# A fused attention and FP4 feed-forward layer on one core: the feed-forward stage rebuilt

## The chip, the cores and the metric

The kernel runs on one core of a Trainium2 chip. A core has a matrix engine (TensorE, PE in the profile), a vector engine (VectorE, DVE), an engine for activation functions (ScalarE, ACT), a general one (GpSimd, POOL) and a queue engine (SyncE, SP) that issues the DMAs. Each runs its own instructions in their written order; they meet only at semaphores. The time is the device time of one execution in microseconds. About half a per cent is what a measurement of this kernel can tell from no change.

## The reference

One transformer layer on 2048 tokens of 128 channels: causal attention with 16 heads of 64 and a relative bias, a layer norm, a gated feed-forward network whose inputs and weights are rounded to a 4-bit float grid in blocks of 16 (with one scale a block), and a second layer norm.

```python
x = _layernorm(x + attention(x, Wq, Wk, Wv, Wp, bp, rel_table))
# attention: softmax(q k / 8 + bias, causal) v for each head, all heads @ Wp + bp
def fp4_quant_dequant(x):
    xb = x.reshape(shape[:-1] + (shape[-1] // 16, 16))
    scale = jnp.maximum(jnp.max(jnp.abs(xb), -1, keepdims=True) / 6.0, 1e-12)
    idx = jnp.searchsorted(_MID, jnp.abs(xb / scale))
    return (_GRID[idx] * jnp.sign(xb) * scale).reshape(shape)
def fp4_linear(x, w):
    return jnp.einsum('bsk,nk->bsn', fp4_quant_dequant(x), fp4_quant_dequant(w))
h = jax.nn.silu(fp4_linear(x, w_gate)) * fp4_linear(x, w_up)      # 352 wide
x = _layernorm(x + fp4_linear(h, w_down))
```

## The kernel before, in words

After a start of some 45 us the 16 heads run one after the other, each in 20 slots (`slot`, L612). A slot handles one group of up to 1024 columns of keys by queries: TensorE computes the scores (`scores`, L431), VectorE adds the bias to those near the diagonal (`add_bands`, L514), ScalarE takes the exponential (`exps`) and rounds it to 16 bits (`prob_high`), GpSimd computes what that rounding lost (`prob_low`, L561), and four slots later TensorE multiplies with the values (`weigh`, L445). Between these, TensorE and VectorE compute the row maxima of the next head (`max_fill`, `max_reduce`), projections, and small moves, in the places that the tables `ODD_USES` and `EVEN_USES` give. The order on every engine is thus written out slot by slot; there is no scheduler.

`beside_last_head` (L660) puts work of the feed-forward stage beside the last head: the 20 steps that round the weights (`fp4_step`, the first ten over 768 columns, the other ten over 352), one step behind each slot on VectorE, the product of the first 512 tokens with Wp (`attend`, L685), and the turning of the weights (`turn_weights`).

Then comes the tail, in four chunks of 512 tokens. For each: `attend` multiplies all heads with Wp, the product is copied (`keep_y`) and turned (`turn_y`), VectorE adds the residual (L1174), computes the norm (`norm`, L1149: statistics, then on ScalarE a square root, then subtract and multiply at L1162), rounds x to the grid (L1177 to L1182: scales, divide, four steps of rounding, multiply), TensorE turns it and multiplies with the gate and up weights (L1021, L1022), ScalarE takes silu, VectorE multiplies and computes scales, GpSimd divides (L772), VectorE and GpSimd round (the four steps of L782, L784 and L785; in the last two each engine takes one of the two halves of 704 columns), GpSimd multiplies by the scale (L788), TensorE turns and multiplies with the down weights (L1067), and VectorE adds the residual (L1193) and normalises again. The rounding adds and subtracts 1.5 x 2^22 times a power of two: L782 cuts out the exponent, L784 clamps it from below and scales it, the two of L785 add and subtract. The tail's loops (L1039 on TensorE, L957 on ScalarE, L1167 on VectorE, L881 on GpSimd) run over the chunks in step.

## Time and profile before

| | us |
|---|---|
| median of 3 runs (lowest, highest) | 909.84 (907.87, 912.06) |
| the profiled execution | 910.25 |
| its span, first to last instruction | 908.4 |
| busy: PE, DVE, ACT, POOL | 790.4, 737.0, 639.5, 659.3 |
| head 7, and the last head | 42.99, 42.91 |
| from VectorE's first feed-forward instruction to the end | 126.93 |

The span is what the trace covers; the execution's time is 1.85 us longer. Busy times of engines overlap, so they don't add up. A matmul's row is longer than the distance to the next, since matmuls are pipelined: the work of TensorE is read from a run of them, first start to last end. A float32 matmul appears as two records. Line numbers below are those of the kernel before, except in the order rows of the changed kernel.

### The profile page before, as it was taken

How to read it: one execution, taken by the hardware profiler on the slowest of the kernel's cores; microseconds unless marked ns; L12 is line 12 of the kernel's file. 1: busy time of each engine (PE TensorE's matmuls, PEld its weight loads, DVE VectorE, ACT ScalarE, POOL GpSimd, SP SyncE). 2: the span in 40 equal slices, each digit the busy share in tenths (PEclk: the TensorE clock that was granted, in tenths of full speed). 3: DMA queues.
4: the chain of work that ended last, by engine and by line, in shares of the span. 5: the costliest groups of instructions: out<-in, count | busy, mean ns of one | idle time of the engine just before them, and what ended most of it. 6: DMA issues, size and time to landing. Idle time of an engine off the chain costs nothing.

```text
span 908.4 us, 27620 instructions
## 1 busy us (share of the span) xinstructions
PE 790.4 (87%) x11063; PEld 621.6 (68%) x11063; DVE 737.0 (81%) x1641; ACT 639.5 (70%) x814; POOL 659.3 (73%) x413
## 2 busy tenths in 40 slices
PE   3578999999999999999999999999999979767463
PEld 2336778777877787778777877787878867434343
DVE  4797788888888888888888888888888896488874
ACT  3347788888888888888888888888888887322220
POOL 4326788889787988798879887978798999133242
PEclk8599999999999999999999999999999999999775
DMA  8321121212212121213030303040303000000000
GB/s 253 94 77 46 40 60 44 57 40 61 61 38 50 51 74 26 68 32 90 10 82 17 98 3 97 3 99 1 99 2 95 3 1 3 1 0 1 12 12 24
DMA packets 65529, 43.72 MB, mean 48 GB/s; under 512 B 42652, under 2 KB 52860, under 8 KB 65404
## 3 DMA queue, kind: packets, MB, share of 16 engines
q1 hardware_dynamic: 64176, 41.35, 17.6%
q8 instruction: 91, 1.49, 0.7%
q10 hardware_dynamic: 1228, 0.59, 0.2%
q14 instruction: 34, 0.28, 0.1%
HBM read 7.16 MB, written 1.08 MB: 9 GB/s over the span
## 4 chain that ended last, share of the span: by engine, by line
PE 60%; DVE 30%; issue 6%; ACT 1%; POOL 1%; SPq 1%; DMA 0%; DVEq 0%; ACTq 0%; POOLq 0%
PE max_scores L407 10%; DVE max_parts L583 9%; PE scoresT L441 9%; PE scoresT L442 9%; PE out_acc L463 6%; PE out_acc L468 6%; PE out_acc L466 6%; PE misc L381 4%; PE misc L391 2%; DVE qk_lo L570 2%; DVE score_operands L508 2%; PE misc L427 2%; DVE out_pair L604 2%; DVE probs L785 1%; PE misc L476 1%
## 5 line engine op out<-in xcount | busy, mean ns | idle before, releaser
L564 POOL TENSOR_TENSOR probs_parts<-probs,probs_parts 128x1024 f16<-128x1024 f32 (+1 forms) x320 | 586.0, 1852 | 137.3 <-ACT probs_parts L543 137.1
L583 DVE TENSOR_REDUCE max_parts<-max_scores 128x1 f32<-128x512 f32 (+2 forms) x576 | 370.0, 656 | 50.8 <-PE max_scores L407 33.2
L536 ACT ACTIVATE probs<-scoresT 128x1024 f32<-128x1024 f32 (+1 forms) x320 | 286.4, 895 | 135.0 <-DVE scoresT L525 64.6
L543 ACT ACTIVATE probs_parts<-probs 128x1024 f16<-128x1024 f32 (+1 forms) x320 | 295.6, 924 | 0.0
L441 PE MATMUL scoresT<-score_operands 128*128 128x256 f16 (+1 forms) x1152 | 262.7, 267 | 3.2 <-DVE score_operands L508 1.8
L442 PE MATMUL scoresT<-score_operands 128*128 128x256 f16 (+1 forms) x1152 | 256.0, 267 | 0.0
L463 PE MATMUL out_acc<-v_head,probs_parts 128*128 128x65 f16 x2176 | 236.1, 193 | 7.3 <-DVE out_pair L604 3.5
L466 PE MATMUL out_acc<-v_head,probs_parts 128*128 128x65 f16 x2176 | 236.3, 193 | 0.0
L468 PE MATMUL out_acc<-v_head,probs_parts 128*128 128x64 f16 x2176 | 235.8, 194 | 0.0
L463 PEld LDWEIGHTS out_acc<-v_head,probs_parts 128*128 128x128 f16 x2176 | 205.7, 98 | 27.8 <-issue 12.5
L407 PE MATMUL max_scores<-score_operands 128*128 128x512 f16 (+3 forms) x640 | 215.1, 349 | 11.1 <-DVE max_parts L583 10.6
L466 PEld LDWEIGHTS out_acc<-v_head,probs_parts 128*128 128x128 f16 x2176 | 205.1, 97 | 13.7 <-issue 0.3
L468 PEld LDWEIGHTS out_acc<-v_head,probs_parts 128*128 128x128 f16 x2176 | 205.3, 97 | 0.0
L442 PEld LDWEIGHTS scoresT<-score_operands 128*128 128x128 f16 x1152 | 112.6, 98 | 26.4 <-issue 2.0
L441 PEld LDWEIGHTS scoresT<-score_operands 128*128 128x128 f16 x1152 | 112.6, 98 | 22.3 <-issue 3.1
L407 PEld LDWEIGHTS max_scores<-score_operands 128*128 128x128 f16 x640 | 62.8, 99 | 30.3 <-issue 26.1
L525 DVE TENSOR_TENSOR scoresT<-scoresT,bias_keys 128x288 f32<-128x288 f32 x128 | 58.6, 458 | 1.2 <-PE scoresT L442 0.7
L381 PE MATMUL misc<-x_parts,w_parts 128*128 128x512 f16 x180 | 49.6, 384 | 9.4 <-DVE v_then_out L501 7.8
L412 PE MATMUL max_scores<-bias_max,idb 128*128 128x144 bf16 (+1 forms) x256 | 52.8, 226 | 0.0
L604 DVE SCALAR_TENSOR_TENSOR out_pair<-out_acc,scales,rden 128x128 f32<-128x128 f32 x128 | 45.0, 351 | 4.8 <-DVE rden L600 0.3
L508 DVE CAST score_operands<-misc 64x512 f16<-64x512 f32 x64 | 44.5, 695 | 3.3 <-PE misc L427 1.4
L484 ACT ACTIVATE qk_hi<-misc,scales 128x512 f16<-128x512 f32 x61 | 41.7, 684 | 7.3 <-PE misc L381 7.3
(155 smaller groups left out, 765.8 us busy)
## 6 DMA issues: line engine op xcount, KB each, us to landing
v_head<-v_then_out SPq DMA_DIRECT2D x16, 520.0 KB, 4.9
score_operands<-qk_hi SPq DMA_DIRECT2D x32, 256.0 KB, 3.3
score_operands<-qk_hi SPq DMA_DIRECT2D x64, 128.0 KB, 3.1
score_operands<-qk_lo SPq DMA_DIRECT2D x64, 128.0 KB, 2.9
probs<-band_scratch SPq DMA_DIRECT2D x1, 1152.0 KB, 6.9
probs_parts<-band_scratch SPq DMA_DIRECT2D x1, 1152.0 KB, 9.9
x_tokens<-in_L_attn_x_dram SPq DMA_DIRECT2D x4, 256.0 KB, 4.0
out_dram<-probs SPq DMA_DIRECT2D x4, 256.0 KB, 2.2
```

The costliest lines, as they stand in the source:

```text
L381: last = pe.matmul(misc[:, 0:512], w16[:, p, a, :], x16[:, b, cols], start=(n == 0), stop=(n == 2))
L407: last = pe.matmul(bank[:, col:col + keys], ma[p][:, t * P:t * P + P], sa[p][:, key:key + keys], start=True, stop=not (own or beside))
L441: pe.matmul(o, sa[p][:, keys], ma[p][:, q0:q0 + w], start=True, stop=False)
L442: last = pe.matmul(o, sc[p][:, keys], mb[p][:, q0:q0 + w], start=False, stop=True)
L463: pe.matmul(o, ph[b][:, col + P * n:col + P * n + P], v_hi1, start=start, stop=False, skip_group_check=True)
L466: pe.matmul(o, pl[b][:, col + P * n:col + P * n + P], v_hi1, start=False, stop=end, skip_group_check=True)
L468: last = pe.matmul(o[:, 0:D], ph[b][:, col + P * n:col + P * n + P], v_low, start=False, stop=end, skip_group_check=True)
L536: act.activation(pr[:, g % NR, 0:n], st[g % 2][:, 0:n], ACT.Exp, scale=exp_scale).then_inc(exp_done, 1)
L543: act.activation(ph[g % 4][:, 0:n], pr[:, g % NR, 0:n], ACT.Copy).then_inc(hi_done, 1)
L564: pool.tensor_tensor(pl[g % 4][:, 0:n], pr[:, g % NR, 0:n], ph[g % 4][:, 0:n], ALU.subtract).then_inc(lo_done, 1)
L583: v.tensor_reduce(dst, src, AX.X, ALU.max).then_inc(mx_reduced, 1)
L604: v.scalar_tensor_tensor(on[:, 2 * c:2 * c + 2, D * (h % 2):D * (h % 2) + D], o[:, :, 0:D], un_v, rden[:].rearrange("p (a o) -> p a o", o= ...
```

## The change

The work is the same; where it is done and in which order is new.

- The 20 steps that round the weights move from the last head to heads 3, 7, 9, 11 and 13, behind the slots that `QUANT_AT` names.
- The first chunk's attention product, norm and rounding of x (`attend`, `stats_x`, `root`, `centre`, `norm_x`, `scale_x`, `clamp_x`, `round_x`, `turn_x`) and the turning of the weights stand in the last head, at the slots in `beside_heads`.
- `attend` takes the heads' outputs as the stationary operand and Wp as the moving one, so that its result needs no turning; the residual is added by four more matmuls with the identity. `keep_y`, `turn_y` and the additions of VectorE are gone, and so is the last addition: `project_down` has one more matmul a tile for it.
- Subtract and multiply of the norms go to ScalarE, as one activation a tile with scale and bias, read from PSUM; VectorE gets a small `centre` for the bias.
- The two steps of exponent and clamp (L782, L784) become two activations, Abs and Relu, on ScalarE; add and subtract (L785) become two scalar_tensor_tensor instructions on VectorE. The half that GpSimd had in L785 comes back to VectorE.
- x after the turn, the output and the norms' small tiles have two buffers, and hidden tiles are turned, copied and multiplied one by one, not in pairs.
- The tail on every engine is a written-out list of calls instead of loops.

```diff
-PEEL = 7
+QUANT_AT = {(3, 4): 0, (3, 6): 1, (3, 9): 2, (3, 12): 3, (3, 17): 4, (7, 4): 5, (7, 9): 6, (7, 17): 7, (9, 9): 8, (9, 17): 9,
...
+        hqt = of[:, 0:12 * P].rearrange("p (t n) -> p t n", t=4)
+        hid, hq, qa, qb = (of[:, 12 * P + 4 * I * n:12 * P + 4 * I * (n + 1)] for n in range(4))
+        y_out = [of[:, 7168:7680], of[:, 7680:8192]]
+        spent = bias_keys[:].rearrange("p h c -> p (h c)")
+        wb, xa, xbb, xq = spent[:, 0:6 * C], spent[:, 0:512], spent[:, 512:1024], spent[:, 1024:1536]
+        spent_max = bias_max[:].rearrange("p h c -> p (h c)").bitcast(F32)
+        xqt = [spent_max[:, 0:512], spent_max[:, 512:1024]]
...
+        def quantise(v, n):
+
+            part, step = divmod(n, 10)
+            w = wraw[:, 0:6 * C] if part == 0 else wraw[:, 6 * C:6 * C + I]
+            if n == 0:
+                v.wait_ge(t_in, 16 * 7)
+            else:
+                v.wait_ge(wquant, n)
+            fp4_step(v, w, w, w, wb, 6 * C if part == 0 else I, step).then_inc(wquant, 1)
...
+        def attend(pe, c, first, end):
+
+            if first == 0:
+                if c:
+                    pe.wait_ge(xn_rd, c)
+                else:
+                    pe.wait_ge(mx_reduced, H * NM)
+            for k in range(first, end):
+                pe.wait_ge(tr_done, NC4 * k + c + 1)
+                for t in range(4):
+                    a = 512 * c + P * t
+                    pe.matmul(bank_a[:, P * t:P * t + P], ot(k)[:, a:a + P], wp_sb[:, k, :], start=(k == t == 0), stop=False,
+                              skip_group_check=True)
+            if end == H // 2:
...
+                    last = pe.matmul(bank_a[:, P * t:P * t + P], id32[:], xb[:, 4 * c + t, :], start=False, stop=True,
+                                     skip_group_check=True)
+                last.then_inc(att_ready, 1)
...
+        def silu(act, c, t):
+            act.wait_ge(gu_ps, 4 * c + t + 1)
+            if c:
+                act.wait_ge(ha_rd, 2 * c - 1 + t // 2)
+            act.activation(hid[:, I * t:I * t + I], st[t % 2][:, 0:I], ACT.Silu).then_inc(silu_rd, 1)
...
+        def stats(v, c, bank, ready, s):
+
+            v.wait_ge(ready, c + 1)
+            for n in range(4):
+                last = v.bn_stats(bn[:, s + n, :], bank[:, P * n:P * n + P])
+            link(v, last)
+            for n in range(4):
+                last = v.bn_aggr(mv[:, s + n, :], bn[:, s + n, :])
+            link(v, last)
+            link(v, v.tensor_scalar(ve[:, s:s + 4], mv[:, s:s + 4, 1], EPS, None, ALU.add))
+            v.reciprocal(ve[:, s:s + 4], ve[:, s:s + 4]).then_inc(var_rd, 1)
...
+        def root(act, b, s):
+            act.wait_ge(var_rd, b + 1)
+            act.activation(rstd[:, s:s + 4], ve[:, s:s + 4], ACT.Sqrt).then_inc(std_rd, 1)
+
+        def centre(v, b, s):
+            v.wait_ge(std_rd, b + 1)
+            v.scalar_tensor_tensor(shift[:, s:s + 4], mv[:, s:s + 4, 0], -1.0, rstd[:, s:s + 4], ALU.mult, ALU.mult).then_inc(shift_rd, 1)
+
+        def norm_x(act, b, c):
+            act.wait_ge(shift_rd, b + 1)
+            for t in range(4):
+                last = act.activation(xb[:, 4 * c + t, :], bank_a[:, P * t:P * t + P], ACT.Identity, bias=shift[:, t:t + 1],
+                                      scale=rstd[:, t:t + 1])
+            last.then_inc(xn_rd, 1)
+
+        def norm_z(act, b, c):
+            act.wait_ge(shift_rd, b + 1)
+            if c > 1:
+                act.wait_ge(out_sems[c - 2], 16)
+            for t in range(4):
+                last = act.activation(y_out[c % 2][:, P * t:P * t + P], ov[:, P * t:P * t + P], ACT.Identity,
+                                      bias=shift[:, 4 + t:5 + t], scale=rstd[:, 4 + t:5 + t])
+            last.then_inc(zn_rd, 1)
+
+        def magic_add(v, a, b):
+
+            return v.scalar_tensor_tensor(a, b, ROUND, a, ALU.add, ALU.add)
+
+        def magic_sub(v, a, b):
+            return v.scalar_tensor_tensor(a, a, ROUND, b, ALU.subtract, ALU.subtract)
...
+        def clamp_x(act, c):
+            act.wait_ge(xa_rd, c + 1)
+            if c == 0:
+                act.wait_ge(consts, FLOOR_SET)
+            act.activation(xbb, xa, ACT.Abs, scale=2.0 ** 22).then_inc(x_abs, 1)
+            act.wait_ge(x_abs, c + 1)
+            act.activation(xbb, xbb, ACT.Relu, bias=floor[:, 0:1]).then_inc(x_clamp, 1)
+
+        def round_x(v, c):
+            v.wait_ge(x_clamp, c + 1)
+            link(v, magic_add(v, xa, xbb))
+            link(v, magic_sub(v, xa, xbb))
+            if c:
+                v.wait_ge(xqt_ps, c)
+            fp4_multiply(v, xa, xq, xscale[:], 4 * C).then_inc(xq_rd, 1)
...
+        def clamp_hid(act, c, k):
+            act.wait_ge(ha_rd, 2 * c + k + 1)
+            act.activation(tile_pair(qb, k), tile_pair(qa, k), ACT.Abs, scale=2.0 ** 22).then_inc(h_abs, 1)
+            act.wait_ge(h_abs, 2 * c + k + 1)
+            act.activation(tile_pair(qb, k), tile_pair(qb, k), ACT.Relu, bias=floor[:, 0:1]).then_inc(h_clamp, 1)
+
+        def round_hid(v, c, k):
+            v.wait_ge(h_clamp, 2 * c + k + 1)
+            link(v, magic_add(v, tile_pair(qa, k), tile_pair(qb, k)))
+            magic_sub(v, tile_pair(qa, k), tile_pair(qb, k)).then_inc(hr_rd, 1)
...
+        def project_down(pe, c, t):
+
+            if t == 0 and c:
+                pe.wait_ge(zn_rd, c)
+            if t == c == 0:
+                pe.wait_ge(norm_done, H * NCH)
+            pe.wait_ge(hqt_rd, 4 * c + t + 1)
+            for n in range(3):
+                rows = min(P, I - P * n)
+                pe.matmul(ov[:, P * t:P * t + P], hqt[0:rows, t, P * n:P * n + P], wd[0:rows, n, :],
+                          start=(t == n == 0), stop=False, skip_group_check=True)
+            last = pe.matmul(ov[:, P * t:P * t + P], id32[:], xb[:, 4 * c + t, :], start=False, stop=True,
+                             skip_group_check=True)
+            if t == 3:
+                last.then_inc(z_ps, 1)
...
+        def beside_heads(engine, eng, u):
+
+
+            h, s = divmod(u, NG)
+            if engine == "dve" and (h, s) in QUANT_AT:
+                quantise(eng, QUANT_AT[h, s])
+            if h < H - 1:
+                return
+            if engine == "pe":
+                if s in (3, 4, 5):
+                    turn_weights(eng, s - 3)
+                if 2 <= s <= 8:
+                    attend(eng, 0, s - 2, s - 1)
+                if s == 9:
+                    attend(eng, 0, 7, 8)
+                if s == 19:
+                    turn_x(eng, 0)
+            elif engine == "act":
+                if s in (3, 4, 5):
+                    keep_weights(eng, s - 3)
+                if s == 10:
+                    root(eng, 0, 0)
+                if s == 12:
+                    norm_x(eng, 0, 0)
+                if s == 14:
+                    clamp_x(eng, 0)
+                if s == 19:
+                    keep_x(eng, 0)
+            elif engine == "dve":
+                if s == 10:
+                    stats_x(eng, 0)
+                if s == 12:
+                    centre(eng, 0, 0)
+                if s == 13:
+                    scale_x(eng, 0)
+                if s == 16:
+                    round_x(eng, 0)
...
+            divide_hid(pool, 2, 0)
+            divide_hid(pool, 2, 1)
+            scale_hid(pool, 2, 0)
+            scale_hid(pool, 2, 1)
...
+            clamp_x(act, 2)
+            keep_hid(act, 0, 2)
+            keep_hid(act, 0, 3)
+            clamp_hid(act, 1, 0)
+            keep_x(act, 2)
+            clamp_hid(act, 1, 1)
+            silu(act, 2, 0)
+            silu(act, 2, 1)
+            root(act, 3, 0)
...
+            attend(pe, 3, 0, 3)
+            turn_hid(pe, 0, 2)
+            turn_hid(pe, 0, 3, hid_kept=2)
+            attend(pe, 3, 3, 6)
+            attend(pe, 3, 6, 8)
+            turn_x(pe, 2, hid_kept=4)
+            project_down(pe, 0, 1)
+            gate_up(pe, 2, 0)
+            gate_up(pe, 2, 1)
...
+            round_x(v, 2)
+            hid_scales(v, 1, 1)
+            round_hid(v, 1, 0)
+            stats_x(v, 3)
+            round_hid(v, 1, 1)
+            gated(v, 2, 0)
+            centre(v, 3, 0)
+            stats_z(v, 0)
+            gated(v, 2, 1)
+            centre(v, 4, 4)
```

VectorE in head 7 (of heads 0 to 15), slots 3 and 4, before. L600 and L604 normalise the heads' output, L583 reduces the row maxima, L522 and L525 add the bias.

```order
L600 RECIPROCAL rden<-out_acc 128x2
L604 SCALAR_TENSOR_TENSOR out_pair<-out_acc,scales,rden 128x2x64
L583 TENSOR_REDUCE max_parts<-max_scores 128x1
L522 TENSOR_TENSOR scoresT<-scoresT,bias_keys 128x16
L525 TENSOR_TENSOR scoresT<-scoresT,bias_keys 128x2x144
L583 TENSOR_REDUCE max_parts<-max_scores 128x1
L600 RECIPROCAL rden<-out_acc 128x2
L604 SCALAR_TENSOR_TENSOR out_pair<-out_acc,scales,rden 128x2x64
```

The same place in the changed kernel:

```order
L609 RECIPROCAL rden<-out_acc 128x2
L613 SCALAR_TENSOR_TENSOR out_pair<-out_acc,scales,rden 128x2x64
L592 TENSOR_REDUCE max_parts<-max_scores 128x1
L990 TENSOR_SCALAR bias_keys<-x_channels 128x768
L531 TENSOR_TENSOR scoresT<-scoresT,bias_keys 128x16
L534 TENSOR_TENSOR scoresT<-scoresT,bias_keys 128x2x144
L592 TENSOR_REDUCE max_parts<-max_scores 128x1
L609 RECIPROCAL rden<-out_acc 128x2
L613 SCALAR_TENSOR_TENSOR out_pair<-out_acc,scales,rden 128x2x64
```

One step over 768 columns now stands between a maximum and the bias of the next slot.

VectorE in the last head, slots 7 to 10, before. L772 to L785 are steps that round the weights.

```order
L604 SCALAR_TENSOR_TENSOR out_pair<-out_acc,scales,rden 128x2x64
L508 CAST score_operands<-misc 64x512
L772 TENSOR_TENSOR score_operands<-x_channels,qinv 128x768
L782 TENSOR_SCALAR score_operands<-score_operands 128x768
L522 TENSOR_TENSOR scoresT<-scoresT,bias_keys 128x16
L600 RECIPROCAL rden<-out_acc 128x2
L604 SCALAR_TENSOR_TENSOR out_pair<-out_acc,scales,rden 128x2x64
L512 COPY v_then_out<-misc 128x512
L784 TENSOR_SCALAR score_operands<-score_operands 128x768
L525 TENSOR_TENSOR scoresT<-scoresT,bias_keys 128x2x144
L785 TENSOR_TENSOR score_operands<-score_operands 128x768
```

In the changed kernel the same engine in slots 8 to 12 of the last head (L776 to L782 are the statistics of the first chunk, L796 is `centre`, L521 copies turned output, from L977 on is `scale_x`):

```order
L517 CAST score_operands<-misc 64x512
L531 TENSOR_TENSOR scoresT<-scoresT,bias_keys 128x16
L609 RECIPROCAL rden<-out_acc 128x2
L613 SCALAR_TENSOR_TENSOR out_pair<-out_acc,scales,rden 128x2x64
L521 COPY v_then_out<-misc 128x512
L534 TENSOR_TENSOR scoresT<-scoresT,bias_keys 128x2x144
L609 RECIPROCAL rden<-out_acc 128x2
L613 SCALAR_TENSOR_TENSOR out_pair<-out_acc,scales,rden 128x2x64
L776 BN_STATS bn<-max_scores 128x6 x4
L779 BN_AGGR mv<-bn 128x2 x4
L781 TENSOR_SCALAR variance_eps<-mv 128x4
L782 RECIPROCAL variance_eps<-variance_eps 128x4
```

The wide steps over 768 columns have left, and statistics and scales of the first chunk have come.

VectorE in the tail, third chunk, before. L788 finishes x of that chunk, L782 to L785 round the hidden tiles of the one before, L1204 multiplies silu with the up product.

```order
L788 TENSOR_TENSOR probs_parts<-score_operands,x_qscale 128x512
L782 TENSOR_SCALAR probs<-probs 128x704 x2
L784 TENSOR_SCALAR probs<-probs 128x704 x2
L785 TENSOR_TENSOR probs<-probs 128x704 x2
L1204 TENSOR_TENSOR probs_parts<-probs_parts,scoresT 128x352 x2
L764 TENSOR_REDUCE x_channels<-probs_parts 128x44
L766 TENSOR_SCALAR x_channels<-x_channels 128x44
L768 RECIPROCAL x_channels<-x_channels 128x44
L769 TENSOR_SCALAR qinv<-x_channels 128x44
L1204 TENSOR_TENSOR probs_parts<-probs_parts,scoresT 128x352 x2
L764 TENSOR_REDUCE x_channels<-probs_parts 128x44
L766 TENSOR_SCALAR x_channels<-x_channels 128x44
```

VectorE in the tail of the changed kernel, around the rounding of the third chunk's x (L816 and L819 are `magic_add` and `magic_sub`):

```order
L848 TENSOR_TENSOR score_operands<-score_operands,scoresT 128x352
L816 SCALAR_TENSOR_TENSOR bias_keys<-bias_keys 128x512
L819 SCALAR_TENSOR_TENSOR bias_keys<-bias_keys 128x512
L996 TENSOR_TENSOR bias_keys<-bias_keys,x_qscale 128x512
L977 TENSOR_REDUCE x_channels<-score_operands 128x44
L979 TENSOR_SCALAR x_channels<-x_channels 128x44
L981 RECIPROCAL x_channels<-x_channels 128x44
L982 TENSOR_SCALAR qinv<-x_channels 128x44
L816 SCALAR_TENSOR_TENSOR score_operands<-score_operands 128x704
L819 SCALAR_TENSOR_TENSOR score_operands<-score_operands 128x704
L776 BN_STATS bn<-max_scores 128x6 x4
L779 BN_AGGR mv<-bn 128x2 x4
```

ScalarE at about the same place (L860 and L862 are `clamp_hid`, L745 `keep_x`, L763 silu, L792 the square root, L890 `keep_hid`, L801 `norm_x`):

```order
L860 ACTIVATE score_operands<-score_operands 128x704
L862 ACTIVATE score_operands<-score_operands,round_floor 128x704
L745 ACTIVATE bias_max<-max_scores 128x512
L860 ACTIVATE score_operands<-score_operands 128x704
L862 ACTIVATE score_operands<-score_operands,round_floor 128x704
L763 ACTIVATE score_operands<-scoresT 128x352 x2
L792 ACT_TABLE_LOAD
L792 ACTIVATE rstd<-variance_eps 128x4
L890 ACTIVATE score_operands<-misc 128x384
L801 ACTIVATE x_tokens<-max_scores,minus_mean,rstd 128x128 x4
L792 ACTIVATE rstd<-variance_eps 128x4
L763 ACT_TABLE_LOAD
```

The steps of several chunks stand between one another, and what VectorE did in L782 and L784 stands on ScalarE.

## Rows read from the trace of the kernel before

**Rows 1.** Five stretches: length, busy of PE, PEld, DVE, ACT, POOL (us), then PEclk
```profile
377.81:420.80 42.99, 41.95 (x654) 34.09 (x652) 37.23 (x85) 36.06 (x45) 37.52 (x24) 1.00 0.21 53
728.48:771.39 42.91, 37.06 (x581) 30.42 (x580) 33.35 (x61) 32.20 (x40) 39.80 (x20) 1.00 0.01 2
771.39:781.47 10.08, 7.66 (x106) 6.26 (x103) 2.34 (x5) 5.03 (x9) 4.19 (x3) 0.83 0.01 2
782.18:790.68 8.50, 6.02 (x15) 2.32 (x13) 7.74 (x24) 0.80 (x2) 0.00 (x0) 1.00 0.00 0
781.47:908.40 126.93, 75.94 (x284) 47.36 (x282) 95.68 (x232) 30.34 (x63) 38.32 (x24) 0.80 0.03 9
```

**Rows 2.** Groups by line and shape, 780 to 909 us, VectorE
```profile
L1174 DVE TENSOR_TENSOR probs<-misc,x_tokens 128x512 f32<-128x512 f32 x4 | 2.8, 692 | 1.4 <-PE misc L1012 0.9 <-DVE qinv L769 0.2
L1162 DVE TENSOR_SCALAR x_tokens<-probs,mv,rstd 128x128 f32<-128x128 f32 x16 | 4.5, 343 | 1.1 <-ACT rstd L932 1.1
L782 DVE TENSOR_SCALAR probs<-probs 128x704 int32<-128x704 int32 x8 | 3.8, 521 | 1.6 <-POOL probs L772 1.6
L784 DVE TENSOR_SCALAR score_operands<-score_operands 128x512 f32<-128x512 f32 x4 | 1.7, 428 | 0.1
L785 DVE TENSOR_TENSOR probs<-probs 128x704 f32<-128x704 f32 x8 | 17.9, 2242 | 0.3
L785 DVE TENSOR_TENSOR score_operands<-score_operands 128x512 f32<-128x512 f32 x8 | 5.5, 692 | 0.3
```

**Rows 3.** The same view, GpSimd
```profile
L785 POOL TENSOR_TENSOR probs<-probs 128x704 f32<-128x704 f32 x8 | 16.3, 2040 | 29.6 <-DVE probs L784 29.3
L772 POOL TENSOR_TENSOR probs<-probs_parts,qinv 128x704 f32<-128x704 f32 x8 | 11.1, 1385 | 44.6 <-DVEq L1209 44.6
```

**Rows 4.** VectorE in order of time, last head
```profile
731.59 0.95 DVE L764 TENSOR_REDUCE x_channels<-x_channels 128x48 f32<-128x768 f32 x1
732.58 0.71 DVE L766 TENSOR_SCALAR x_channels<-x_channels 128x48 f32<-128x48 f32 x1
...
740.30 2.37 DVE L782 TENSOR_SCALAR score_operands<-score_operands 128x768 int32<-128x768 int32 x1
...
745.12 2.79 DVE L785 TENSOR_TENSOR score_operands<-score_operands 128x768 f32<-128x768 f32 x1
...
766.47 0.53 DVE L785 TENSOR_TENSOR score_operands<-score_operands 128x352 f32<-128x352 f32 x1
...
772.03 0.53 DVE L788 TENSOR_TENSOR x_channels<-score_operands,x_channels 128x352 f32<-128x352 f32 x1
```

**Rows 5.** Waits, 730 to 780 us: total, times, longest
```profile
PE out_acc L463 <- DVE out_pair L604: 3.5, 2, 1.9
```

**Rows 6.** ScalarE in order of time, from 842 us
```profile
842.83 1.28 ACT L938 ACT_TABLE_LOAD   x1
844.12 0.82 ACT L938 ACTIVATE probs_parts<-scoresT 128x352 f32<-128x352 f32 x2
```

**Rows 7.** TensorE in order of time, w_down products, early and late in the tail
```profile
822.63 2.94 PE L1067 MATMUL out_acc<-w_down_t,score_operands 128*128 128x128 f32 x24 [1.01 <-ACT score_operands L946]
...
896.37 5.49 PE L1067 MATMUL out_acc<-w_down_t,score_operands 128*128 128x128 f32 x24 [1.01 <-ACT score_operands L946]
```

**Rows 8.** TensorE in two stretches of the tail
```profile
781.47:800.00 18.53, 14.53 (x44) 1.00 0.00 0
860.00:880.00 20.00, 12.96 (x32) 0.61 0.04 13
```

**Rows 9.** The chain in order of time, first chunk of the tail
```profile
790.72 0.67 PE misc L1047 x4
...
793.51 0.59 PE scoresT L1021 x2
794.10 0.61 PE scoresT L1022 x2
```

**Rows 10.** The chain at the very end
```profile
905.26 0.51 DVE probs L1162 x2
```

572 lines of the change are left out of this document (302 added, 270 removed).

## The prediction

> **What bounds the kernel now.** I read the stretches first, then the groups of the tail, VectorE's instructions in order of time and the chain of waits. In head 7 TensorE is busy 41.95 of 42.99 us, VectorE 37.23 and GpSimd 37.52 [rows 1]: the heads are TensorE's, with 5.8 us of air on VectorE. The last head has no maxima of a next head to compute and yet takes 42.91 us; GpSimd is busy 39.80 of them [rows 1]. In the tail of 126.93 us VectorE is busy 95.68 (75%), TensorE 75.94, GpSimd 38.32, ScalarE 30.34 [rows 1], so VectorE's sum and the 31.25 us in which it waits make the tail. Two things lengthen its instructions. An add over 704 columns takes 2.24 us while GpSimd runs the same (2.04) on its half [rows 2, 3], but over 512 columns without GpSimd 0.69 and over 352 in the last head 0.53 [rows 2, 4]: a line through these gives 0.89 at 704. And in the last head a tensor_scalar over 768 columns takes 2.37 us where 704 columns take 0.52 in the tail, and one of 48 columns takes 0.71 [rows 2, 4]: GpSimd works nearly without a pause there.
>
> **Where VectorE's tail starts.** Before, at 781.47. After, the first tail instruction is the statistics of chunk 1, which wait for that chunk's `attend`, placed behind the last scores (the last exponential ends at 771.39, TensorE is through some 0.5 us earlier). TensorE then has a `weigh` (about 0.75, estimated), `turn_x` 0.67 [rows 9], 36 matmuls at 2.94 / 12 = 0.245 [rows 7], 8.8 us, and one `gate_up`, 0.59 + 0.61 [rows 9]: 11.4 us from 770.5, so 782. The start stays at 781.5, but the whole x part of chunk 0 is then done.
>
> **VectorE's sum in the tail.** From 95.7: minus both residual additions, 8 x 0.69 = 5.5 [rows 2]; minus subtract and multiply, twice the 4.5 of one group [rows 2], 9.0; minus exponent and clamp, 16 instructions of 704 at 0.52, 8.3 (7.6 busy, as neighbours overlap), and 8 of 512 at 0.43, 3.4 [rows 2]; the 8 adds of 704, 17.9 [rows 2], become 16 at 0.89, 14.3 (GpSimd's half comes back). Seven `centre` on four columns add 1.3, at an estimated 0.19 each (below the 0.34 of 128 columns, [rows 2]). Out goes chunk 0's x part: from its statistics to its last multiply VectorE was busy 7.74 [rows 1], less the 1.1 and 0.9 already counted, 5.8. In come the last `normalise` and `keep_out`, which before lay ahead of 781.47, half of the 2.34 there [rows 1], 1.2. Together 95.7 - 5.5 - 9.0 - 7.6 - 3.4 - 17.9 + 14.3 + 1.3 - 5.8 + 1.2 = 63.3 us.
>
> **What comes on top.** *GpSimd beside it.* 16 instructions of 1.39 us remain on GpSimd [rows 3], 22 us. A divide follows directly on the scales, when VectorE goes on to `scale_x`, `round_x` or `round_hid`, all with two SBUF operands. The one measured pair adds up: 0.89 + 1.39 = 2.28 against 2.24 [rows 2, 3]. No row shows a scalar_tensor_tensor beside GpSimd; bounds 0 and 22 us, I take 10, as about half of the 16 meet such an instruction in the written order. Of this the Trainium skill ("SBUF — State Buffer", section "SBUF: two separate sides") says that a VectorE instruction with two SBUF inputs and a GpSimd one that reads SBUF exclude each other for the whole instruction; the pair agrees, and by this rule the new rounding is hit like the old one.
> *VectorE waiting.* Walking through the three written lists with these durations, I find VectorE nearly always behind, waiting 4 to 5 us in all at chunk borders (for `clamp_hid`, two activations of 0.8 each, estimated from the 0.41 of silu's two in 0.82 [rows 6], doubled, and for `root`), and 9 us at the end: after the last `round_hid` come multiply 1.4, two turns and copies 2.5, products 1.5, then root, four activations and the output (2.6 from the last instruction's end to the span's, [rows 10]). Bounds: 9 and the 31.25 of before; I take 13.5.
> *TensorE's clock.* Twelve products take 2.94 us early and 5.49 late [rows 7], at granted clocks of 1.00 and about 0.6, that is at 2.4 GHz and mostly 1.2 GHz [rows 8]. After, TensorE's tail is, at the high level: three `attend` 26.5, 16 `gate_up` 19.2, 64 products of `project_down` 15.7, turns 10, leftovers of the last head 4: 75 us. It was busy 14.53 of 18.53 us where the clock was 1.00, and 12.96 of 20 (with instructions twice as long, so half the work) where it was 0.61 [rows 8]; with 75 us of work in some 95 it should stay near 1.0 until the last chunk. There I charge 4 us.
> *Table loads.* Square root and silu alternate; a load is 1.28 us and the silu after it starts at once, as 842.83 + 1.28 = 844.12 [rows 6]. The changed order has 13 loads against 10, three more with two of them in the last head; beside VectorE's path I cost them at nothing, bound 3 x 1.28 = 3.8. The Trainium skill ("ScalarE: Activation LUTs", "What ACT_TABLE_LOAD costs") adds 1.38 us of drain to each; the row shows none, and by that rule the sum would be 4 us longer.
>
> **The last head.** Gone are 20 rounding steps with 22.5 us of VectorE (from the first of them to the last, [rows 4]), which stalled `weigh` for 3.5 us [rows 5]. New are: TensorE 8.8 + 2.0 us in slots 2 to 9, where it had none of that (before, the products lay in slots 13 to 20); ScalarE root with two table loads 2.8, four activations, `clamp_x` and `keep_x`, some 6 us in slots 10 to 19 (1.28 of [rows 6] twice, the rest estimated from silu's 0.41 for 352 columns). GpSimd's 37 us of work stay and it is starved for longer in slots 2 to 9. Bounds -4 (only the stall leaves) and +6 (all of ScalarE's); I take +3.
>
> **The heads 3 to 13.** The same 22.5 us, with GpSimd as busy beside them (37.5 of 43). Air is there (5.8 us a head, 4 to 6 needed), but TensorE fills one maximum bank while VectorE reads the other, so a delay of over about 1.2 us (estimated: the slot of 42.99 / 20 = 2.15 less the one maximum of some 0.65 and a bias that must go first) reaches TensorE. Of the 20 steps those of up to 1.3 us are then hidden. Four are as long as 2.37 and 2.79 [rows 4] and cost some 1.2 each over that, 4.9; two of 1.5 cost 0.6. Some fall where the order has room, and I take 4. Bounds 0 and 22.5.
>
> **The sum.** 781.5 + 63.3 + 10 + 13.5 + 4 + 3 + 4 = 879.3 span; the execution is 1.85 longer and the profiled one 0.41 over the median: 880.7, so 880.
>
> **Rivals.** *The lists fit (27%).* Nothing in the heads, no loss in the last one, 3 us from GpSimd, clock held: 880 - 4 - 3 - 7 - 4 = 862. For it: VectorE has 5.8 us of air a head [rows 1]. Against: the port waits of [rows 4] depend on phase, and no order of this kind hid them before.
> *GpSimd excludes VectorE fully (8%).* Each of the sixteen delays VectorE by its whole 1.39 us, 22 in place of 10: 892. For it: the pair of [rows 2, 3] adds up in full. Against: several of the sixteen run beside statistics, which read PSUM.
> *TensorE's clock falls (10%).* At 0.7 the 75 us take 107 from 771: 878, plus 7 for heads and last head, plus the end's 9 at low clock: 894. For it: [rows 8]. Against: density.
> *Slower than before (3%).* The same mechanism deeper: fixed order on five engines means that a late TensorE leaves each engine idle, which lowers the clock further. It decides below g = 0.59: 771 + 7 + 75/g + 9 reaches 914 there; at 0.55, 923. The stretches at 0.60 make it possible, since each product there takes 1.87 times as long.
> *No gain (2%).* The tail's 50 us are given back in the heads: all 22.5 and 31 of waiting.
>
> **How the numbers follow.** The forecast has 50%, its own range 870 to 892. The range for 8 in 10 reaches to the fitting lists and to the low clock: 858 to 898. Half a per cent is 4.5 us, what a measurement of this kernel can tell from no change: faster 0.95, within it 0.02, slower 0.03.
>
> **What would show it.** Start: VectorE's first `stats_x` outside the last head near 785 to 789. Sum: VectorE busy 70 to 75 in the tail, scalar_tensor_tensor of 704 columns at 0.89 alone and near 2.2 beside GpSimd. Heads 7, 11 and 13 longer than 42.99 by 0.5 to 1.5, even ones at their old length. PEclk at 0.9 or more up to the last 20 us. Wrong would be: a VectorE that waits over 20 us in the tail, a last head over 50 us, or ScalarE as what the chain runs through, since its work there rises to some 65 us.

## The result, and the profile after

The changed kernel takes 886.93 us (median of 4 runs, 884.52 to 887.88) against 910.88 (907.87 to 912.06) for the one before in the same comparison: a ratio of 0.9738, 95% interval 0.9704 to 0.9772. The profiled execution took 886.11 us, its span is 884.3. The forecast was 880, its range 858 to 898.

The stretches that answer to [rows 1], in the view by windows (length, busy of PE, PEld, DVE, ACT, POOL with their counts, then PEclk, DMA share and GB/s). In order: head 7, the last head, from the last exponential's end to VectorE's first statistics, the tail from there, and its last part:

```profile
384.58:431.35 46.77, 42.63 (x654) 34.27 (x652) 42.03 (x88) 36.06 (x45) 38.48 (x24) 1.00 0.19 48
740.60:787.66 47.06, 42.92 (x654) 39.98 (x652) 22.36 (x61) 39.21 (x53) 35.44 (x20) 0.96 0.01 2
787.66:795.98 8.32, 8.22 (x66) 7.60 (x65) 0.00 (x0) 4.01 (x5) 6.06 (x3) 1.00 0.01 3
795.98:884.30 88.32, 66.61 (x489) 55.72 (x487) 68.44 (x168) 54.62 (x100) 22.18 (x16) 0.90 0.04 13
860.00:884.30 24.30, 12.94 (x76) 11.92 (x76) 10.24 (x32) 10.85 (x22) 5.22 (x4) 0.70 0.11 33
```

Against [rows 1] the tail is 88.32 us long where it was 126.93, and VectorE is busy 68.44 of it, not 95.68. But head 7 has grown from 42.99 to 46.77 us and the last head from 42.91 to 47.06. Read from each head's first exponential to the next one's:

| head | 1 | 2 | 3 | 4 | 5 | 6 | 7 | 8 | 9 | 10 | 11 | 12 | 13 | 14 | last |
|---|---|---|---|---|---|---|---|---|---|---|---|---|---|---|---|
| before | 42.99 | 46.27 | 42.99 | 46.28 | 43.00 | 46.27 | 42.99 | 46.27 | 42.97 | 46.28 | 43.21 | 46.27 | 43.00 | 39.68 | 42.91 |
| after | 42.99 | 46.27 | 45.56 | 46.27 | 42.97 | 46.28 | 46.77 | 46.27 | 45.95 | 46.27 | 44.60 | 46.28 | 46.60 | 39.67 | 47.06 |

Exactly the five heads that hold rounding steps are longer, by 14.3 us together. The account of the spans, 908.4 to 884.3: start and head 0 -2.2 (the first exponential starts at 42.89 instead of 44.62, which scatters between 43 and 46 over the runs below), heads 1 to 14 +14.3, all of it in the five; the last head +4.15; from its end to VectorE's first statistics 8.32 for 10.08, -1.76; the tail -38.6. Sum -24.1. Of the tail's 38.6, 27.2 are less work of VectorE (95.68 to 68.44) and 11.4 are less waiting (31.25 to 19.88).

VectorE in the tail by line and shape (busy in sum, mean ns of one, then idle before), beside [rows 2]:

```profile
L816 DVE SCALAR_TENSOR_TENSOR score_operands<-score_operands 128x704 f32<-128x704 f32 x8 | 10.5, 1316 | 0.7 <-ACT score_operands L862 0.4
L819 DVE SCALAR_TENSOR_TENSOR score_operands<-score_operands 128x704 f32<-128x704 f32 x8 | 7.1, 891 | 0.3
L816 DVE SCALAR_TENSOR_TENSOR bias_keys<-bias_keys 128x512 f32<-128x512 f32 x3 | 4.7, 1578 | 0.2 <-DVE qinv L982 0.2
L796 DVE SCALAR_TENSOR_TENSOR minus_mean<-mv,rstd 128x4 f32<-128x4 f32 x7 | 3.1, 437 | 0.7 <-ACT rstd L792 0.7
```

and GpSimd, beside [rows 3]:

```profile
L985 POOL TENSOR_TENSOR score_operands<-score_operands,qinv 128x704 f32<-128x704 f32 x8 | 11.1, 1387 | 34.1 <-DVEq L856 34.1
L996 POOL TENSOR_TENSOR score_operands<-score_operands,x_channels 128x704 f32<-128x704 f32 x8 | 11.1, 1385 | 20.4 <-DVE score_operands L819 20.4
```

L816 adds the rounding constant, L819 takes it away; both have the same operands and shapes. The second takes 891 ns, the first 1316 on the mean and, of 512 columns, 1578 against 692: it is the first to meet GpSimd's divide (L985), which itself is no slower than before, 1387 ns. One such meeting in order of time (start, duration), first VectorE, with its next pair of instructions, then GpSimd:

```profile
829.79 2.13 DVE L816 SCALAR_TENSOR_TENSOR score_operands<-score_operands 128x704 f32<-128x704 f32 x1
831.95 0.89 DVE L819 SCALAR_TENSOR_TENSOR score_operands<-score_operands 128x704 f32<-128x704 f32 x1
834.46 0.86 DVE L816 SCALAR_TENSOR_TENSOR score_operands<-score_operands 128x704 f32<-128x704 f32 x1
```

```profile
829.78 1.39 POOL L985 TENSOR_TENSOR score_operands<-score_operands,qinv 128x704 f32<-128x704 f32 x1 [3.84 <-DVEq L856]
```

GpSimd starts at 829.78 and VectorE 0.01 behind it; VectorE's 2.13 are nearly GpSimd's 1.39 and its own 0.89. When both are done, the next pair has its free length. VectorE's waits from the last head's end on (in all, times, longest):

```profile
DVE bn L776 <- PE max_scores L720: 8.8, 1, 8.8
DVE bn L776 <- PE out_acc L903: 8.8, 1, 8.8
DVE minus_mean L796 <- ACT rstd L792: 0.7, 2, 0.5
```

It waits once at the start, for chunk 1's attention products, and once at the end, for the last down projection; in between hardly at all.

### The profile page after: what moved, and what is told of

The parts are those of the page before. It is cut to its first block, busy times and chain, and to the rows that moved or that the text cites. A ratio compares the mean times of both kernels' runs of the same rounds, so it can differ in the third digit from the quotient of the medians.

```text
span 884.3 us, 28114 instructions
## 1 busy us (share of the span) xinstructions
PE 789.6 (89%) x11303; PEld 641.1 (72%) x11303; DVE 718.8 (81%) x1593; ACT 669.7 (76%) x861; POOL 643.4 (73%) x406
## 4 chain that ended last, share of the span: by engine, by line
PE 54%; DVE 31%; issue 8%; ACT 2%; POOL 1%; SPq 1%; DMA 0%; POOLq 0%; ACTq 0%; DVEq 0%
DVE max_parts L592 12%; PE max_scores L416 9%; PE scoresT L450 7%; PE scoresT L451 7%; PE out_acc L472 6%; PE out_acc L477 6%; PE out_acc L475 5%; PE misc L390 4%; DVE qk_lo L579 3%; PE misc L400 2%; DVE score_operands L517 2%; DVE out_pair L613 2%; PE misc L436 2%; PE max_scores L714 1%; DVE scoresT L534 1%
## 5 line engine op out<-in xcount | busy, mean ns | idle before, releaser
L472 PEld LDWEIGHTS out_acc<-v_head,probs_parts 128*128 128x128 f16 x2176 | 205.8, 98 | 23.1 <-issue 10.3
## 6 DMA issues: line engine op xcount, KB each, us to landing
probs_parts<-band_scratch SPq DMA_DIRECT2D x1, 1152.0 KB, 10.6
```

The costliest lines, as they stand in the source:

```text
L472: pe.matmul(o, ph[b][:, col + P * n:col + P * n + P], v_hi1, start=start, stop=False, skip_group_check=True)
```

## Experiments

**What made five heads longer.** Theory A: VectorE's steps stand in the way of its maxima, for which TensorE waits, and the price is set by where a step stands. The first rival: the heads grow for another reason (DMA, ScalarE), or by VectorE's total. For whom TensorE waits in head 7 (in all, times, longest), before and then in the changed kernel:

```profile
PE misc L476 <- DVE score_operands L508: 0.7, 1, 0.7
PE max_scores L407 <- DVE max_parts L583: 0.2, 1, 0.2
```

```profile
PE max_scores L416 <- DVE max_parts L592: 2.2, 4, 1.2
PE out_acc L472 <- issue: 1.3, 1, 1.3
PE misc L485 <- DVE score_operands L517: 0.5, 1, 0.5
```

The wait for VectorE's maxima has grown from 0.2 to 2.2 us, and neither ScalarE nor GpSimd is in this list. For the 1.3 at `out_acc` the profile names no engine.

*The steps left out.* `quantise` only counts its semaphore up.

```diff
-            fp4_step(v, w, w, w, wb, 6 * C if part == 0 else I, step).then_inc(wquant, 1)
+            v.sem_inc(wquant, 1)
```


> The changed kernel without the 20 steps on VectorE that round the weights (they stay unrounded; their semaphore is still counted). Theory A: the heads 3, 7, 9, 11 and 13 of the changed kernel are longer than before by 2.57, 3.77, 2.98, 1.39 and 3.60 us (14.3 in all) only because of these steps; without them each is 42.97 to 43.2 again, and the span falls from 884.3 to about 870. Rival B: something else of the change (other code, other semaphores) slows the odd heads; then they stay long and the span falls by less than 5 us.


Measured: 872.02 us, ratio to before 0.9576 (0.9551 to 0.9602), 14.9 below the changed kernel. Heads 3, 7, 9, 11 and 13 are back at 42.97 to 43.00, the last head stays 47.05. So the 14.3 us are the steps', and the last head's growth isn't.

*The same steps in the kernel before.* Everything of the kernel before, with the steps at the new places instead of in the last head.

```diff
-            if engine == "dve" and NG + 1 <= u < NG + 21:
-                part, step = divmod(u - NG - 1, 10)
...
+                if engine == "dve" and divmod(u, NG) in QUANT_AT:
+                    quantise(eng, QUANT_AT[divmod(u, NG)])
```


> The kernel before with one part of the change alone: its 20 rounding steps stand in heads 3 to 13, behind the slots of the changed kernel, and no longer in the last head; the tail is as before. Theory A: the heads gain the same 14.3 us, the last head falls from 42.9 to about 39 (GpSimd's work of 37 us and little else), the tail stays 137; span 908.4 + 14.3 - 4 = 919, slower than before by 1.1%. Rival B: the last head without the steps gives back more than the heads cost, and the span is below 905.


Measured: 919.12 us, ratio 1.01 (1.0073 to 1.0127). The heads grow as in the changed kernel, to 45.56, 46.77, 45.96, 44.60 and 46.58 for 3, 7, 9, 11 and 13. The last head, by windows:

```profile
742.01:780.41 38.40, 36.76 (x582) 30.10 (x580) 13.64 (x42) 32.54 (x40) 35.86 (x20) 1.00 0.01 2
```

It falls from 42.91 to 38.40 (the old products of the first chunk are still in it): moving the steps saves 4.5 us there and costs 14.3 in the heads. By itself this part of the change loses 9.8 us of head time, and the kernel is 9.3 us slower than before's 909.82 beside it.

*Probes.* What a slot can hide was measured with one instruction, a tensor_tensor over 768 columns, whose length is read from the trace. It stands in each of 24 slots of heads 3 to 14, in two kernels with different slots, both without the rounding steps.

```diff
+        def probe(v):
+            w = wraw[:, 0:6 * C]
+            v.tensor_tensor(w, w, w, ALU.max).then_inc(probed, 1)
```


> The changed kernel without its rounding steps, and instead one more tensor_tensor over 768 columns with two SBUF operands on VectorE (about 2.2 us beside GpSimd, 0.96 alone) behind 24 slots, two a head in heads 3 to 14, apart so far that VectorE has caught up between them. Theory A: a delay of VectorE reaches the program's end by its length less an air that belongs to the slot; from the staircase of the changed kernel (slot 4: 0.95 us cost 0.86; slot 6: 1.86 cost 0.73; slot 9: 1.94 cost 1.4; slot 17: 2.17 cost 1.2) I expect costs from 0.5 to 2.1 us by slot, the same for a slot in all odd heads, 24 to 40 us in all. Rival B, as the prediction had it: an air of 1.2 us everywhere; each costs 1.0, and the whole 24.

> As e2_probe with 24 other slots, among them slots 4, 6, 9 and 17 of odd heads, where the rounding steps stood. Theory A: slot 4 costs nearly all of the probe (2.0), slot 6 about 1.0, slot 9 about 1.7, slot 17 about 1.2. Rival B: each 1.0.


Measured: spans 895.3 and 897.4 us (one execution each, 897.6 and 899.29). How much later the exponentials start behind a probe than in the kernel without steps is its cost, and its length less its cost is the air of its slot:

| slot (odd heads) | 2 | 4 | 5 | 6 | 9 | 10 | 12 | 13 | 16 | 17 | 19 |
|---|---|---|---|---|---|---|---|---|---|---|---|
| length of the probe | 0.95 | 1.70 | 0.96 | 2.64 | 2.35 | 1.00 | 1.63 | 0.95 | 1.17 | 2.17 | 0.95 |
| cost | 0.88 | 1.64 | 0.65 | 1.23 | 1.78 | 0.45 | 1.10 | 0.45 | -0.01 | 1.19 | 0.87 |
| air | 0.07 | 0.06 | 0.31 | 1.41 | 0.57 | 0.55 | 0.53 | 0.50 | 1.18 | 0.98 | 0.08 |

In even heads slots 5 and 17 have 0.97 and 0.94 of air, slots 2 and 19 0.08. Two odd heads agree within 0.04 wherever a slot was probed in both; even ones do so in slot 2, but heads 12 and 14 stand apart (slot 4 of head 12 cost 3.22 for a length of 1.71, which no run here explains). The 24 costs of the first kernel add up to 24.6 us, which rival B's 24 fits as well; what speaks against an equal air is the single slots, with costs from nothing (slot 5 of head 10) to 2.27 (slot 7 of head 11). So the air is not 1.2 us everywhere but from nothing to 1.9 (slot 15 of head 12), and the same instruction is 0.95 long in some slots and 2.35 in others.

*The steps moved to slots with air.* Only the table changes.

```diff
-QUANT_AT = {(3, 4): 0, (3, 6): 1, (3, 9): 2, (3, 12): 3, (3, 17): 4, (7, 4): 5, (7, 9): 6, ...
+QUANT_AT = {(1, 16): 0, (2, 5): 1, (2, 17): 2, (3, 16): 3, (4, 5): 4, (6, 5): 5, (6, 17): 6, ...
```


> The changed kernel with its 20 rounding steps of the FFN weights moved to other slots, and nothing else: steps go only where the probe run measured air (time in which VectorE does not set the length of a slot), which is slot 16 of odd heads (1.18 us of air), slots 5 and 17 of even heads (0.94 to 0.97), and slot 10 of head 9. Theory A (the 14.3 us that heads 3 to 13 grew by is the work that falls into slots whose air is under 0.6 us, so the place of a step decides its price, not the number of steps): heads that got steps grow by at most 0.3 us each, 1 to 2.5 us together, and the kernel takes about 873 to 875 us, 12 to 14 below the changed kernel and within 3 of the kernel that leaves the steps out (872.0). Rival B (20 steps cost some 14 us wherever they stand, through VectorE's total or GpSimd's port): 885 to 888 us, no change. Half way (879 to 881) would say that a step of 1.3 us does not fit 1 us of air even so.


Measured: 872.67 us (870.82 to 875.66, 5 runs), ratio 0.9578 (0.9557 to 0.9598), 14.3 below the changed kernel. Every head is as long as without the steps, within 0.03 us; they cost nothing. But one thing more had changed: they take 11.6 us of VectorE together, where in the changed kernel they take 27.8. Two of the steps, in order of time, in the changed kernel (VectorE, then what GpSimd does there):

```profile
210.18 1.86 DVE L979 TENSOR_SCALAR x_channels<-x_channels 128x48 f32<-128x48 f32 x1
...
419.01 2.17 DVE L993 TENSOR_TENSOR x_channels<-x_channels,bias_keys 128x768 f32<-128x768 f32 x1
```

```profile
209.87 2.13 POOL L573 TENSOR_TENSOR probs_parts<-probs,probs_parts 128x1024 f16<-128x1024 f32 x1 [1.61 <-ACT probs_parts L552]
...
418.24 2.13 POOL L573 TENSOR_TENSOR probs_parts<-probs,probs_parts 128x1024 f16<-128x1024 f32 x1 [1.03 <-ACT probs_parts L552]
```

and in the kernel with the steps in other slots:

```profile
163.86 0.18 DVE L977 TENSOR_SCALAR x_channels<-x_channels 128x48 f32<-128x48 f32 x1
...
412.28 1.18 DVE L991 TENSOR_TENSOR x_channels<-x_channels,bias_keys 128x768 f32<-128x768 f32 x1
```

A tensor_scalar of 48 columns takes 1.86 us when it meets a GpSimd instruction (its end, 212.04, is that of GpSimd's, 212.00), and 0.18 when not. So place and GpSimd had changed together, and which of them made the price was open.

*GpSimd freed in the five heads.* The steps stay at the changed kernel's slots.

```diff
         def prob_low(pool, i, h, g):
...
+            if h in (3, 7, 9, 11, 13):
+                pool.memset(pl[g % 4][:, 0:n], 0.0).then_inc(lo_done, 1)
+            else:
```


> The changed kernel, but in the five heads that hold the rounding steps (3, 7, 9, 11, 13) GpSimd's low half of the probabilities is a plain fill with zeros, which reads nothing (those heads' low part is left out of the result); the steps stay in their slots. In the changed kernel the 20 steps take 27.8 us of VectorE, with a step of 48 columns at 1.86 beside a GpSimd instruction of 2.13; in the slots with air the same 20 took 11.6 us, at other moments of GpSimd's rhythm, so place and GpSimd changed together there. Theory A (most of the 14.3 us is GpSimd's hold on VectorE's steps, and the slots' own air would have hidden nearly all of them at their free length): the steps shrink to 11 to 13 us, and heads 3, 7, 9, 11, 13 grow by 0.9, 0.5, 0.4, 0.4, 0.3, together 2.4 us instead of 14.3 (each step's free length less the air that the probes measured in its slot, where positive); the kernel takes about 875. Rival B (the slots have too little air for any step, GpSimd or not): the steps shrink and the heads still grow by over 8 us together, the kernel at 880 or more.


Measured: 875.58 us (4 runs), ratio 0.961 (0.9589 to 0.963). The steps take 11.9 us, and heads 3, 7, 9, 11, 13 are 43.63, 43.40, 43.34, 43.17, 43.15: +0.66, +0.43, +0.35, +0.19, +0.18 against the kernel without steps, 1.8 in all where 2.4 were expected and 14.3 stood in the changed kernel. The same two steps, VectorE in order of time, and GpSimd's fill beside the first:

```profile
212.86 0.66 DVE L982 TENSOR_SCALAR x_channels<-x_channels 128x48 f32<-128x48 f32 x1
...
417.59 0.95 DVE L996 TENSOR_TENSOR x_channels<-x_channels,bias_keys 128x768 f32<-128x768 f32 x1
```

```profile
212.53 0.95 POOL L574 MEMSET probs_parts<- 128x1024 f16 x1 [3.39 <-ACT probs_parts L552]
```

2.17 has become 0.95. So of the 14.3 us some 12.5 go when GpSimd reads nothing, and some 1.8 are steps in slots too tight even at their free length. By the steps' lengths, 27.8 us against 11.9, they are mainly VectorE's waits for GpSimd. How much of them is something else is not shown: the fill is also shorter (0.95 us for 2.13), and GpSimd no longer waits behind a step, as it does in the changed kernel (2.44 at 420.73, behind the step of 419.01). The slot decides through both: how much air it has, and where in GpSimd's rhythm it lies.

**What the tail's parts are worth.** *The norms back on VectorE.*

```diff
-            v.scalar_tensor_tensor(shift[:, s:s + 4], mv[:, s:s + 4, 0], -1.0, rstd[:, s:s + 4], ALU.mult, ALU.mult).then_inc(shift_rd, 1)
+            for t in range(4):
+                last = v.tensor_scalar(dst[:, P * t:P * t + P], src[:, P * t:P * t + P], mv[:, s + t, 0:1], rstd[:, s + t:s + t + 1],
+                                       ALU.subtract, ALU.mult)
```


> The changed kernel with subtract and multiply of both norms back on VectorE (four tensor_scalar from PSUM in place of each centre, no activations). Theory A, VectorE makes the tail: each of 7 blocks in the tail takes 1.13 us there (as before) in place of a centre of 0.16 that waited for GpSimd up to 1.1; VectorE's sum rises by 5 us, and the span by 4 to 6. Rival B, ScalarE is as tight as VectorE: its 10.5 us of activations less, the span stays within 2 us.


*The clamp back on VectorE*: it does all four rounding steps of the kernel before (exponent, clamp, add, subtract), and the clamp on ScalarE is gone.

```diff
-            v.wait_ge(h_clamp, 2 * c + k + 1)
-            link(v, magic_add(v, tile_pair(qa, k), tile_pair(qb, k)))
-            magic_sub(v, tile_pair(qa, k), tile_pair(qb, k)).then_inc(hr_rd, 1)
+            v.wait_ge(ha_rd, 2 * c + k + 1)
+            for step in range(3):
+                link(v, fp4_round_step(v, tile_pair(qa, k), tile_pair(qb, k), NH, step))
+            fp4_round_step(v, tile_pair(qa, k), tile_pair(qb, k), NH, 3).then_inc(hr_rd, 1)
```


> The changed kernel with the clamp of the rounding back on VectorE (two tensor_scalar, then add and subtract as tensor_tensor; Abs and Relu gone from ScalarE). Theory A: 16 tensor_scalar of 704 columns at 0.44 from start to start and 6 of 512 at 0.36 come to VectorE in the tail, 9.2 us, plus waits for GpSimd by the two-port forms, some 3; less the waits for clamp_hid; the span rises by 8 to 12. Rival B: the hop to ScalarE and back cost as much as it saved; the span rises by under 3 us or falls.


Measured: 894.71 and 901.91 us (ratios 0.9825, 0.979 to 0.9861, and 0.9911, 0.9879 to 0.9942), that is +7.8 and +15.0 over the changed kernel; both more than expected. By stretches, which leave the scatter of the start out: the norms cost 1.2 us in the last head (48.30) and 5.9 from its end on, where VectorE is busy 75.23 us instead of 68.44; the clamp 2.2 (49.25) and 11.8, with VectorE at 79.58. In the tail each us taken from VectorE is about a us of the kernel (5.9 for 6.8, 11.8 for 11.1). What the expectations left out is the last head. Three parts of the tail's gain were run by themselves: these two, 5.9 and 11.8 us, and the first chunk's x part, below, 11.95; together 29.7 of the 38.6. The new form of `attend` without turning and additions, the order of the lists and the second buffers were not run by themselves, so what each of them is worth stays open.

*GpSimd's divide and multiply of the tail left out, as fills.*

```diff
-                fp4_divide(pool, tile_pair(hid, k), tile_pair(qa, k), half_scale(qinv, k), NH).then_inc(ha_rd, 1)
+                pool.memset(tile_pair(qa, k), 1.0).then_inc(ha_rd, 1)
```


> The changed kernel in which GpSimd's 16 divides and multiplies of the tail are memsets over the same columns: they read nothing (that part of the computation is left out; what is computed on is a constant). Theory A, GpSimd and VectorE exclude one another where both read two operands or a two-port form runs: first instructions of round_x and round_hid fall from 1.3 to 1.6 us mean to 0.69 and 0.89, the small ones to 0.16 and 0.2, 9 us of VectorE in all; the span falls by 8 to 11, some 1 to 2 of it since a memset is shorter than 1.39 in the last chain. Rival B: the waits are for something else (semaphores, the first use of data); the span falls by under 3.


Measured: 879.0 us, ratio 0.9666 (0.9637 to 0.9696), -7.9; from the last exponential to the end 87.55 us instead of 96.64. The same groups as above:

```profile
L816 DVE SCALAR_TENSOR_TENSOR score_operands<-score_operands 128x704 f32<-128x704 f32 x8 | 7.0, 881 | 0.9 <-ACT score_operands L862 0.7
L816 DVE SCALAR_TENSOR_TENSOR bias_keys<-bias_keys 128x512 f32<-128x512 f32 x3 | 2.1, 690 | 0.2 <-DVE qinv L982 0.2
L796 DVE SCALAR_TENSOR_TENSOR minus_mean<-mv,rstd 128x4 f32<-128x4 f32 x7 | 1.1, 159 | 1.2 <-ACT rstd L792 1.2
```

The differences are 8 x 0.435 = 3.5, 3 x 0.888 = 2.7, 7 x 0.278 = 1.9, and 3 x 0.384 = 1.2 for the scales of 32 columns (565 to 181 ns): 9.2 us of VectorE waiting for GpSimd. VectorE's busy time after the last head falls by as much, from 68.44 to 59.29. The time of the kernel is a weaker witness, since a fill takes 0.68 us where a divide takes 1.39 and so shortens GpSimd's part too.

**The last head.** *The first chunk's whole x part behind the last head*, its attention products included.

```diff
-                if 2 <= s <= 8:
-                    attend(eng, 0, s - 2, s - 1)
...
+            attend(pe, 0, 0, 8)
+            weigh(pe, 0, H - 1, NG - 4)
```


> The changed kernel with the first chunk's product, norm and rounding of x at the beginning of the tail in place of the last head (the turning of the weights stays there). Theory A: the last head falls from 47.05 us to 38 (as in e7), since TensorE and ScalarE lose what made it long; the tail grows by TensorE's 8.8 us and what is left of the chain to the first gate_up, 11 in all; the span rises by 1 to 3 us, so that this part of the change is worth little. Rival B, as the prediction had it: the last head falls only by 3 to 4, the tail grows by 10 to 12, and the span rises by 7 or more.


Measured: 888.25 us, ratio 0.9763 (0.9732 to 0.9793), +1.3. The last head is 35.66 us instead of 47.06, so the x part costs 11.4 us there; from the last exponential to the end it is 108.59 instead of 96.64, so 11.95 come back. A tie: the x part is neither cheap in the head nor dear.

For whom TensorE waits in the last head, before (beside the stall of [rows 5]) and then in the changed kernel:

```profile
PE scoresT L441 <- ACT probs L536: 1.3, 1, 1.3
```

```profile
PE scoresT L450 <- ACT probs L545: 4.1, 3, 2.0
```

The stall behind VectorE is gone, and the wait for ScalarE's exponentials has grown to 4.1 us. TensorE's own busy time has grown as well, to 42.92 us of 47.06.

**Versions that might beat both.** *The end of the tail*, over the steps in slots with air: chunk 3's products go to the bank that the attention has left, so the first half of them stands before the last two turns. ScalarE copies the second hidden tile before it normalises chunk 2. The lines below are TensorE's list alone.

```diff
-            turn_hid(pe, 3, 2)
             project_down(pe, 3, 0)
-            turn_hid(pe, 3, 3, hid_kept=14)
             project_down(pe, 3, 1)
+            turn_hid(pe, 3, 2)
+            turn_hid(pe, 3, 3, hid_kept=14)
```


> The kernel with the steps in slots with air, and in the tail the last FFN chunk's down projection in the matmul bank that the attention has left, instead of the one that the chunk before still holds, so that the first two tiles of chunk 3 are projected before the last chunk's third turn, and ScalarE turns before it normalises chunk 2. Theory A (at the end of the tail TensorE's products of chunk 3 at the low clock stand in line behind the last turn, and half of them can go before it): about 3 us less than the kernel with the steps in slots with air alone. Rival B (the end is set by VectorE's last rounding, 8 to 9 us of chain behind it that has no product of the other tiles in it): no change, within 0.7 us.


Measured: 869.34 us (868.46 to 871.25, 5 runs), ratio 0.9546 (0.9533 to 0.956), 3.3 below the kernel with the other slots alone, as theory A has it. VectorE's last wait, for TensorE's products, is 5.53 us instead of 8.78 in the changed kernel; the last statistics, with the idle time before them in brackets, first there, then here:

```profile
877.92 0.89 DVE L776 BATCH_NORM_STATS2 bn<-out_acc 128x6 f32<-128x128 f32 x4 [8.78 <-PE out_acc L903]
```

```profile
860.88 0.89 DVE L774 BATCH_NORM_STATS2 bn<-max_scores 128x6 f32<-128x128 f32 x4 [5.53 <-PE max_scores L906]
```

*The first chunk split* over that: its products in slots 12 to 19 of the last head, norm and rounding behind it.

```diff
-                if 2 <= s <= 8:
-                    attend(eng, 0, s - 2, s - 1)
+                if s >= 12:
+                    attend(eng, 0, s - 12, s - 11)
...
-                if s == 16:
-                    round_x(eng, 0)
```


> The kernel with both edits before it, and the first 512 tokens split: their attention products stay in the last head, from slot 12 on, while their norm, rounding and turning (VectorE and ScalarE) go behind the head, with TensorE's attention of the second chunk beside them. Theory A (the first chunk's VectorE and ScalarE work makes the last head 47.05 us long against 38.4 without it, and moving it back saves those 8.7 us and costs a wait of VectorE at the start of the tail and its own 5.5 us of work there): the last head is 38 to 39.5 us, the tail 5 to 7 us longer, and the kernel 2 to 4 us less than the one with both edits. Rival B (the run that moved the whole chunk behind the head came out 1.3 us slower, because the first gate product comes later, and here it is as late): no gain, 0 to 2 us slower.


Measured: 873.10 us (872.08 to 875.95, 5 runs), ratio 0.9594 (0.9575 to 0.9614), 3.8 above. Theory A fails in both numbers. The last head and the stretch behind it (columns as at the top):

```profile
726.45:766.85 40.40, 38.79 (x631) 36.57 (x630) 13.63 (x42) 33.55 (x44) 36.07 (x21) 1.00 0.01 2
766.85:795.00 28.15, 24.11 (x231) 21.86 (x230) 17.30 (x46) 16.44 (x27) 5.57 (x4) 0.88 0.01 1
```

The last head is 40.40, 6.6 shorter and not 7.5 to 9. The rest is 104.35 us long instead of 93.41, 10.9 more and not 5 to 7. VectorE's second `gated` of chunk 0, first here and then in the kernel with both edits:

```profile
793.35 0.95 DVE L849 TENSOR_TENSOR score_operands<-score_operands,scoresT 128x352 f32<-128x352 f32 x2
```

```profile
791.42 0.94 DVE L849 TENSOR_TENSOR score_operands<-score_operands,scoresT 128x352 f32<-128x352 f32 x2
```

With the last exponentials ending at 766.85 and 773.89 it starts 26.5 us behind them instead of 17.5: 9.0 is lost there, more than VectorE's own 5.5. TensorE's waits from 766.85 to 795 show 4.0 of it:

```profile
PE max_scores L712 <- ACT x_tokens L799: 4.0, 1, 4.0
```

The second chunk's `attend` was to run beside the first chunk's norm, but it writes the bank that the norm reads, so it waits for ScalarE to be through. Behind it `gate_up` needs clamp, rounding and turn. The rest of the 9.0 and the other 2 us are not traced. Rival B (0 to 2 us slower) has the sign, and is too small as well.

## Why the prediction was right or wrong

The time, 886.9 against 880, lies within the own range of the forecast (870 to 892), and the sign is as forecast. The terms are further off than the sum. The heads came out 10.3 above their term, the last head 1.2, waiting and clock 2.4; VectorE's sum came out 4.1 below, the start of the tail 4.0 and GpSimd beside it 0.8. So 13.9 too little and 8.9 too much leave the 5 us by which the span of 879.3 missed 884.3. That they cancel is luck: with the first group alone the time would have come out near 894, outside the forecast's own range.

- *Heads 3 to 13: forecast +4, measured +14.3.* This is the step that failed. It took 22.5 us of steps at their lengths in the last head and gave every slot 1.2 us of air. The air goes from nothing to 1.9 by slot, with nearly nothing in slot 4, where four of the steps stand, and the steps took 27.8 us, since a tensor_scalar of 48 columns waits for GpSimd as a wide instruction does. Where the delay reaches TensorE, at the maxima, it had right. The text had the bound of 22.5. It also had the right cause of the long rows [rows 4], GpSimd's pace, and named its phase in a rival, but took the steps' lengths over from the last head and did not ask at which moment of that pace each step starts in its new slot. Its forecast for the heads (0.5 to 1.5 more in 7, 11 and 13) met 3.8, 1.4 and 3.6, and it left out 3 and 9, at 2.6 and 3.0. Even heads stayed, as forecast.
- *Last head: +3, measured +4.15.* The sum of a gain and a loss: -4.5 for the steps (the forecast had the stall of 3.5, [rows 5]) and +8.7 for the new x part in place of the old products, from 38.40 to 47.06. Both are larger than the forecast's terms, and that the difference comes out near is luck too. That ScalarE's new work would hold TensorE up fits the row of 4.1 above; TensorE's own busy time grew by 5.9.
- *Where the tail starts: forecast 788.5 with the heads' 7, measured 795.98.* 781.47 - 2.2 for the start + 14.3 + 4.15 - 1.76. The walk of TensorE's leftovers (10.6 us behind the last exponential, measured 8.32) was right to some 2 us; the 2.2 are the scatter of the start.
- *VectorE's sum, 63.3:* 68.44 less the 9.2 of contention is 59.2. 4.1 too high; half of that is that before, the tensor_scalar of four columns (L1158) took 457 ns on the mean (some 0.93 us beside a GpSimd instruction, 0.17 otherwise) and now 209, 8 x 0.25 = 2.0, contention that the forecast carried over unseen. The rest is not traced.
- *GpSimd beside it: 10, measured 9.2.* Right in size and in who is hit; that the wait falls on the first instruction only, and on ones of four columns too, was not in it.
- *Waiting and clock: 13.5 + 4, measured 19.9.* VectorE is idle 19.9 us of the tail's 88.32: 8.8 in the wait at its end, 4.2 behind its last instruction (880.07 to 884.3), the other 6.9 in small pieces. The clock is 0.70 in the last 24.3 us (0.53 in the last 24.3 before) and was 1.00, 0.91 and 1.00 in the stretches of 20 us ahead of it. Tail in all: 90.8 forecast, 88.32 measured.
- *Table loads:* twelve of them from the last head on, 1.28 us each, where before had nine: three more, as forecast. The Trainium skill's drain of 1.38 us ("ScalarE: Activation LUTs", "What ACT_TABLE_LOAD costs"), by which the sum would have been 4 us longer, shows in no row here either: ScalarE in order of time, last head,

```profile
766.77 1.28 ACT L792 ACT_TABLE_LOAD   x1
768.06 0.20 ACT L792 ACTIVATE rstd<-variance_eps 128x4 f32<-128x4 f32 x1
768.28 1.28 ACT L545 ACT_TABLE_LOAD   x1
769.58 0.92 ACT L545 ACTIVATE probs<-scoresT 128x896 f32<-128x896 f32 x1
```

each activation begins 0.01 to 0.02 us after the load's end.

The rule of the Trainium skill ("SBUF — State Buffer", section "SBUF: two separate sides") that both instructions exclude each other is borne out: 1.39 + 0.89 against 2.13, and 9.2 us gone when GpSimd reads nothing. The same section lets the tensor_scalar contend too (as an instruction that can use both port pairs) and gives the pair to whichever starts first; the row of 48 columns at 1.86, which ends with GpSimd's, agrees. The forecast used the rule in the tail and not in the heads, where it makes most of the 12.5 us.

Of the signs that the text named, VectorE's first statistics of the tail (785 to 789, measured 795.98) and its busy time there (70 to 75, measured 68.44) missed for the reasons above. The instruction of 704 columns takes 0.89 us alone and 2.13 beside GpSimd, as said. VectorE's 19.9 us of idle time lie just under the 20 that would have been wrong.

The rivals: the clock stayed at 0.9 or more up to the last 24 us, and GpSimd did not take its whole 22 us. That the lists fit (862) was out by 24.9 us. The heads are 14.3 of it, and with another table of slots that part comes true; but even then the kernel takes 872.67, since the last head's loss and GpSimd's 9.2 us stay. The gain in the tail, 38.6 us, is not given back: the heads and the last head take 18.5 of it.

## What to carry to other kernels

Where an engine has air on the mean, measure it slot by slot before something is moved in: put one instruction of known length in each slot and read how much later the next slot starts. And ask what else holds a port at that moment; 20 small instructions cost 14.3 us or nothing by a table of 20 places. An engine's long rows beside another's are a question of phase, so their mean from one place says little about another.

## What the runs showed of the hardware

- The one that starts second waits. In the changed kernel's tail GpSimd's divide starts first each time, if only by 0.01 us (829.78 against 829.79), and takes 1387 ns, as before (1385). In the kernel with the steps in slots with air it is the other way round in several places. A step of VectorE, then what GpSimd does beside it, 2.53 us where nothing is in its way 2.13:

```profile
253.12 0.95 DVE L983 TENSOR_TENSOR x_channels<-x_channels,qinv 128x768 f32<-128x768 f32 x1
```

```profile
253.53 2.53 POOL L571 TENSOR_TENSOR probs_parts<-probs,probs_parts 128x1024 f16<-128x1024 f32 x1 [0.76 <-ACT probs_parts L550]
```

- VectorE's wait does not depend on its own instruction's length: 48 columns took 1.86 us instead of 0.18, four columns 437 ns on the mean instead of 159.
- A single-source instruction is hit too: the tensor_scalar over 48 columns waits, though it reads one tensor. It even waits for a fill, which reads nothing: from 212.86 for 0.66 us, to the end of the fill at 213.48, and the same at 570.88 (22 columns, 0.65 us). The scalar_tensor_tensor instructions of the tail were at their free length beside fills, 881 and 690 ns.
- Not every instruction waits: in the changed kernel the step that is a tensor_reduce over 768 columns (206.50, 0.94 us) and the one that is a reciprocal over 48 (218.56, 0.44 us) run beside GpSimd's 2.13 and take what they take with GpSimd on fills, 0.94 and 0.44.
